# Keys of token batches spread head by head, the token stage's end taken apart, and the last two expert tiles added to their tokens by one-hot products on chip

### Which function is being tuned?

```python
f = fftshift(fft2(images)); power = abs(crop of 192 x 192)      # (64, 3, 192*192)
tokens = einsum('bnf,ef->bne', power sorted by radius in 16 bins, W) + b
h = concat([cls, tokens], 1) + positions                        # (64, 17, 192)
h = layernorm(h + causal_attention(h))                          # 12 heads of 16
# block
x = h + attention(layernorm(h)) @ proj
t = layernorm(x)                                                # 1088 tokens
top_val, top_idx = top_k(t @ gate.T + gate_b, 2)
score = softmax(top_val)
out = sum over the 2 chosen experts e of score_e * (gelu(t @ w1[e].T + b1[e]) @ w2[e].T + b2[e])
return layernorm(h + x + out)
```

### What does the change do?

In the token stage the keys of every batch but the last are spread by six VectorE instructions per half, one per head, instead of one broadcast product; the addition of the token bias to the positions is written as another instruction form; the last step is scaled and joined in halves, each as its gather lands; the last batch's key matmuls go first and signal on their own; the first attention layer's TensorE program starts when the queries are there, while its first scores still wait for the keys; and the last two pairs of bins are written out instead of looped.

In the expert stage, the results of the last two tiles (LAST = 2) are no longer scattered. Instead `late` holds each token's share in those tiles, 36 more products give each place of them its share, VectorE writes one-hot matrices scaled by it (`spread_to`), and TensorE multiplies these with the tiles' results in on-chip memory. The results' region is filled with zeros beforehand, so that entries of the last two tiles read zero. Results that were loaded back are multiplied by their shares and added to the tokens on VectorE, and the last normalisation is on ScalarE. Fillers become fewer in three places.

```diff
             n = BATCH if isinstance(b, int) and b == 0 else P
-            for t in range(4):
+            at_end = isinstance(b, int) and b == PAIRS
+            for t in ((2, 3, 0, 1) if at_end else range(4)):
                 for h in range(2):
                     last = pe.matmul(ps[0:KH, 3 + t // 2, t % 2 * P:t % 2 * P + n], W["wqk"][0:KH + h, h, t * KH:(t + 1) * KH],
                                      batchT[0:KH + h, j % 2, h, 0:n], start=(h == 0), stop=(h == 1))
+                if at_end and t == 3:
...
@@ -585,7 +589,7 @@
         turn(PAIRS, PAIRS)
         busy_work(pe, W, ps[:, 7, :], 1)
         project(PAIRS, PAIRS)
-        busy_work(pe, W, ps[:, 7, :], 3)
+        busy_work(pe, W, ps[:, 7, :], 1)
 
     def program_scalar(act):
...
+            at_end = isinstance(n, int) and n == STEPS - 1
+            act.wait_ge(gathered[j % RING], n // RING * 32 + (16 if at_end else 32))
+            at_least(act, points_done, 2 * (n - SCALED + 1))
             for half in range(2):
-                last = act.activation(scaled[:, j % SCALED, half, :].rearrange("p (d s b) -> p d s b", d=PARTS, s=2),
+                if at_end and half == 1:
+                    act.wait_ge(last_half, 16)
+                act.activation(scaled[:, j % SCALED, half, :].rearrange("p (d s b) -> p d s b", d=PARTS, s=2),
                                       rows[:, j % RING, half, :].rearrange("p (d s b) -> p d s b", d=PARTS, s=2
                                                                            )[:, :, ::-1, :], ACT.Identity,
-                                      scale=swaps[:, 0, bass.ds(2 * n + half, 1)])
...
             first, count = (0, 1) if cls_batch else (2 * b - 1, 2)
             n = count * BATCH
-            dve.wait_ge(batch_mm, b + 1)
+            if isinstance(b, int) and b == PAIRS:
+                dve.wait_ge(last_k, 1)
+            else:
+                dve.wait_ge(batch_mm, b + 1)
             part = ps[0:KH, 4, h * P:h * P + n].rearrange("p (s b) -> p s b", b=BATCH)
-            dve.tensor_tensor(by_position(k_own[:, h], first, count),
-                              part[:, None, :, :].to_broadcast([KH, HPH, count, BATCH]),
-                              W["own"][:, :, None, None].to_broadcast([KH, HPH, count, BATCH]), ALU.mult).then_inc(k_out, 1)
+            if isinstance(b, int) and b == PAIRS:
+                dve.tensor_tensor(by_position(k_own[:, h], first, count),
+                                  part[:, None, :, :].to_broadcast([KH, HPH, count, BATCH]),
+                                  W["own"][:, :, None, None].to_broadcast([KH, HPH, count, BATCH]), ALU.mult).then_inc(k_out, 1)
+            else:
+                for head in range(HPH):
+                    last = dve.tensor_scalar(by_position(k_own[:, h], first, count)[:, head], part, W["own"][:, head, None],
+                                             None, ALU.mult)
+                last.then_inc(k_out, 1)
 
         def join_ends(t):
...
+                dve.wait_ge(scaled_done, 2 * n + half + 1)
                 kept, other = [buf.rearrange("p (c a s b) -> p c a s b", c=CHANNELS, a=2, s=2)
                                for buf in (rows[:, j % RING, half, :], scaled[:, j % SCALED, half, :])]
                 for a in range(2):
                     last = dve.scalar_tensor_tensor(out=points[:, j % SWAPPED, :, :, half, a * HALF_BATCH:(a + 1) * HALF_BATCH],
                                                     in0=kept[:, :, a], scalar=swaps[:, 1, bass.ds(2 * n + half, 1)],
                                                     in1=other[:, :, a], op0=ALU.mult, op1=ALU.add)
-            last.then_inc(points_done, 1)
+                last.then_inc(points_done, 1)
...
             pe.wait_ge(W["pads_set"], 17)
-            qk_complete(pe)
+            pe.wait_ge(W["q_out"], BINS // 2 + 1)
         by_units([(1, scores), (0, project_v), (1, own_values), (2, p_transposes), (3, values), (4, o_transposes)], G + 1)
...
+            eng.wait_ge(y_sent[j], 16 * len(range(j, MT - LAST, 4)))
         at = k * TPAD
...
+    def clear_results(sp):
+
+        sp.wait_ge(W["pads_set"], 17)
+        zeros = W["q"][:, 0, TOKENS:TPAD]
+        n = TOPK * TPAD // KH * (DIM // (TPAD - TOKENS))
+        sp.dma_start(results[0:TOPK * TPAD].rearrange("(p a) (b n) -> p (a b) n", p=KH, n=TPAD - TOKENS),
+                     zeros[:, None, :].to_broadcast([KH, n, TPAD - TOKENS])).then_inc(cleared, 16)
 
...
                            W["row_number"][:, :, :, None].to_broadcast([P, TOPK, TT, MT]), ALU.mult).then_inc(numbers_set, 1)
+        pool.tensor_tensor(late[:, :, :, :], reached[:, :, :, MT - LAST:MT], reached[:, :, :, MT - LAST + 1:MT + 1], ALU.subtract
+                           ).then_inc(member_set, 1)
+        pool.wait_ge(member_set, 2)
+        pool.tensor_tensor(late[:, :, :, :], late[:, :, :, :],
+                           share[:, :, :].rearrange("p t k -> p k t")[:, :, :, None].to_broadcast([P, TOPK, TT, LAST]), ALU.mult
+                           ).then_inc(numbers_set, 1)
...
-        for i in range(MT + 2):
+        pool.wait_ge(cleared, 16)
+        for i in range(MT):
             if i + 4 < MT:
                 gather_rows(i + 4)
-            if i >= 2:
+            if 2 <= i < MT - LAST + 2:
...
         last.then_inc(inverse_mm, 1)
-        busy_work(pe, W, psum[:, 6, :], 4)
+        pe.wait_ge(numbers_set, 2)
+        pe.wait_ge(cwT_done, 3)
+        for t in range(TT):
+            n = tile_rows(t)
+            for k in range(TOPK):
+                last = pe.matmul(psum[:, LATE_BANK, 0:LAST], here[0:n, k, t, :], late[0:n, k, t, :],
+                                 start=(t == 0 and k == 0), stop=(t == TT - 1 and k == TOPK - 1))
+        last.then_inc(inverse_mm, 1)
+        busy_work(pe, W, psum[:, 6, :], 1)
 
...
-        for t in range(TT):
-            pe.matmul(sum_of(t), W["identity"], x_all[:, t, :], start=(t % 3 != 1), stop=False)
         pe.wait_ge(cwT_done, 3)
-        for t in range(TT):
-            pe.matmul(sum_of(t), cwT[:, t * P:(t + 1) * P], W["b2"], start=False, stop=False)
-        busy_work(pe, W, psum[:, 0, :], 2)
-        pe.wait_ge(diag_set, 1)
+        pe.wait_ge(spread_set, LAST)
         for c in range(NC):
-            pe.wait_ge(back_in[c], 16 * TOPK * (2 if c == NC - 1 else 1))
-            for t in range(c * 3, c * 3 + 3):
-                n = tile_rows(t)
-                for k in range(TOPK):
-                    last = pe.matmul(sum_of(t), diag[0:n, k, t, :], back[0:n, t, k, :], start=False, stop=(k == TOPK - 1 and t % 3 != 0))
+            chunk = range(c * 3, c * 3 + 3)
+            for t in chunk:
+                pe.matmul(sum_of(t), cwT[:, t * P:(t + 1) * P], W["b2"], start=(t % 3 != 1), stop=False)
+            for n in range(LAST):
+                if c == 0:
+                    pe.wait_ge(y_done, MT - LAST + n + 1)
+                for t in chunk:
+                    last = pe.matmul(sum_of(t), spread_to[:, n, t, :], y[:, (MT - LAST + n) % 4, :], start=False,
+                                     stop=(n == LAST - 1 and t % 3 != 0))
             last.then_inc(summed, 1)
...
 
-        for k in range(TOPK):
-            for t in range(TT):
-                last = act.activation(diag[:, k, t, :], W["identity"], ACT.Copy, scale=share[:, t, k:k + 1])
-        last.then_inc(diag_set, 1)
-        act.wait_ge(eps_set, 1)
+        load_choice(act, 1)
+        act.wait_ge(W["fills_set"], 2)
         act.activation(unused[:, :], eps[:, :], ACT.Sqrt)
-        load_choice(act, 1)
         for c in range(NC):
             act.wait_ge(stat, 2 * (c + 1))
             var = mv[:, c * 3:c * 3 + 3, 1:2]
             act.activation(var, var, ACT.Sqrt, bias=eps[:, 0:1]).then_inc(rooted, 1)
+            act.wait_ge(powed, 2 * (c + 1))
+            for t in range(c * 3, c * 3 + 3):
+                last = act.activation(normed[:, t, :], x_all[:, t, :], ACT.Identity, scale=mv[:, t, 1:2], bias=shift[:, t, :])
+            last.then_inc(final, 1)
 
     def program_vector(dve):
         attention_done(dve)
         dve.wait_ge(W["in"], W["in_n"])
...
+        dve.tensor_tensor(from_tile[:, :, :], token_f[:, MT - LAST:MT, None].to_broadcast([P, LAST, TT]),
+                          W["multiples"][:, None, :].to_broadcast([P, LAST, TT]), ALU.subtract).then_inc(sh, 1)
+        dve.wait_ge(inverse_mm, 2)
+        dve.tensor_copy(late_share[:, :], psum[:, LATE_BANK, 0:LAST]).then_inc(sh, 1)
 
...
 
-        by_tiles(dve, [(0, place_w1), (2, copy_y)])
-
+        def spread_last(i, j):
+
+            if isinstance(i, int) and 3 <= i < 3 + LAST:
+                dve.wait_ge(sh, 13 + 2 * TOPK)
+                for t in range(TT):
+                    last = dve.tensor_scalar(spread_to[:, i - 3, t, :], W["iota"], from_tile[:, i - 3, t, None],
+                                             late_share[:, i - 3, None], ALU.is_equal, ALU.mult)
+                last.then_inc(spread_set, 1)
+
```

(103 more changed lines are left out.)

### Where does the old version spend its time?

The page is one execution under the profiler, slowest core; times in us unless marked ns, Lnnn a source line. Parts: engine busy times, 40 slices in busy tenths (PEclk is TensorE's granted clock), DMA queues, the critical chain, the costliest instruction groups (busy, mean ns, idle before and its releaser), DMA issues. The chain is left out here.

```text
span 819.9 us, 16886 instructions
## 1 busy us (share of the span) xinstructions
PE 737.2 (90%) x5839; PEld 627.3 (77%) x5840; DVE 545.5 (67%) x1115; ACT 436.6 (53%) x840; POOL 447.4 (55%) x370
## 2 busy tenths in 40 slices
PE   6999999999999970399988988999999999999996
PEld 5788888888888860398888888866667767999995
DVE  5799898999999970566666666589848862222213
ACT  2677777777777781244444444334333313555561
POOL 3477787787777750777777777300370314544320
PEclk9999999999999995599999999999999989999998
DMA  9843446874577885655555555320000691111104
GB/s 246 235 125 120 130 145 175 226 205 140 154 201 215 263 248 118 205 153 148 154 154 151 149 147 151 104 65 2 1 1 2 253 268 48 56 47 51 43 27 125
DMA packets 82445, 111.72 MB, mean 136 GB/s; under 512 B 27258, under 2 KB 61854, under 8 KB 82014
## 3 DMA queue, kind: packets, MB, share of 16 engines
q1 hardware_dynamic: 69358, 75.64, 32.1%
q0 software_dynamic: 11776, 34.62, 14.6%
q10 hardware_dynamic: 1266, 0.86, 0.4%
HBM read 91.04 MB, written 20.06 MB: 135 GB/s over the span
## 5 line engine op out<-in xcount | busy, mean ns | idle before, releaser
L577 PE MATMUL psum<-power,tT 128*128 128x192 f32 x864 | 158.5, 339 | 52.9 <-DVE tT L690 52.5
L577 PEld LDWEIGHTS psum<-power,tT 128*128 128x128 f32 x864 | 144.5, 196 | 64.6 <-issue 41.7
L315 PE MATMUL ps<-dft,fold 112*112 112x97 f32 x1536 | 170.9, 266 | 17.5 <-DVE folded L392 8.0
L315 PEld LDWEIGHTS ps<-dft,fold 112*112 112x112 f32 x1536 | 165.3, 181 | 26.1 <-DVE folded L392 14.7
L518 POOL DMA_INDIRECT rows<-power_table,rank_row x144 | 144.1, 1001 | 61.6 <-issue 42.0
L287 POOL TENSOR_TENSOR ss<-uv 97x388 f32<-97x388 f32 x96 | 117.7, 1247 | 80.5 <-ACT uv L355 80.5
L690 DVE SCALAR_TENSOR_TENSOR tT<-rows,swaps,scaled 128x192 f32<-128x192 f32 x288 | 101.0, 412 | 66.5 <-ACT scaled L628 66.2
L628 ACT ACTIVATE scaled<-rows,swaps 128x384 f32<-128x384 f32 x144 | 80.7, 607 | 119.8 <-DMA rows<-power_table,rank_row 112.6
L392 DVE TENSOR_TENSOR folded<-ps,far 112x388 f32<-112x388 f32 x192 | 98.5, 553 | 14.7 <-ACT far L343 14.7
L409 DVE TENSOR_TENSOR uv<-ps,odd 97x388 f32<-97x388 f32 x192 | 98.5, 554 | 14.3 <-ACT odd L348 12.7
L280 POOL TENSOR_TENSOR fold<-img 112x896 f32<-112x896 f32 x47 | 99.7, 2122 | 13.6 <-DMA img<-in_x 9.2
(11 more groups left out here) (176 smaller groups left out, 924.7 us busy)
## 6 DMA issues: line engine op xcount, KB each, us to landing
img<-in_x SPq DMA_DIRECT2D x48, 784.0 KB, 4.9
power_table<-power SPq DMA_DIRECT2D x16, 576.0 KB
power<-in_w_tok SPq DMA_DIRECT2D x3, 1728.0 KB, 10.4
power_table<-power SPq DMA_DIRECT2D x2, 2328.0 KB
power<-in_w SPq DMA_DIRECT2D x8, 579.0 KB, 8.0
power<-in_w SPq DMA_DIRECT2D x4, 1152.0 KB, 11.9
rows<-power_table,rank_row POOLq DMA_INDIRECT x144, 3.1
expert_inputs<-normed SPq DMA_DIRECT2D x3, 288.0 KB, 2.6
```

What stands on the lines that cost most here:

```text
L315: last = pe.matmul(ps1[0:HALF, j % 2, i, col:col + FREQ], fold[:, j // UPG % FOLD_RING, part, x0:x0 + HALF], dft[:, part * FREQ:(part + 1) ...
L577: last = pe.matmul(ps[:, q % 2, 0:DIM], points[:, j % SWAPPED, c, s].rearrange("p h b -> p (h b)"), wt[:, c, s, chunk, :], start=(chunk == ...
```

### What were the times without the change?

| what | value |
|---|---|
| median of 3 runs | 821.94 us (819.5 to 822.5) |
| the profiled execution | 821.71 us |
| its span in the trace | 819.9 us |
| TensorE busy | 737.2 us, 90% |
| VectorE busy | 545.5 us, 67% |
| GpSimd gathers of the token stage (L518), 144 | 144.1 us, 1001 ns each, about 0.30 us between two |
| points on VectorE (L690), 288 of 128x192 | 101.0 us, four of them in 1.41 us |
| keys spread on VectorE (L665), 16 of 96x768 | 24.0 us, 1.51 us each |
| the third key spread from the end | 524.25 to 525.75 us |
| addition from PSUM on VectorE, 128x192 (L1220) | 348 ns |
| statistics of three tiles (L770, L774) | 0.89 and 0.31 us |
| last scatter of results issued | 797.78 us |
| last three normalisations on VectorE | 815.89 to 817.14 us |
| output's last store issued | 817.58 us |

### What happened to the run time?

The edit hardly moved the run time (+0.41%).

The changed kernel takes 823.44 us (median of 42 runs, 820.60 to 828.52) against 820.98 us for the kernel before in the same session (42 runs, 816.36 to 826.23). The ratio is 1.0041, 95% interval 1.0029 to 1.0052: slower by about 3.4 us of 821 (the two medians are 2.5 us apart). Its profiled execution took 822.51 us, with a span of 820.4 us (before: 821.71 and 819.9).

A forecast was written before the change was run, and what follows sets the result against it. The prediction took a chain with two shortened stretches, token stage end and tail, and a third, the router, that pays: 821.9 - 2.2 - 1.6 + 1.2 = 819.3 us, half a microsecond less giving 818.8; 80% range 814.0 to 823.0.

The forecast's parts named there:

- The end of the token stage: Last projection to first scores: earlier key spread and value projection off the path win 2.4 us, 2.2 in the sum.
- Six key instructions: Token stage, VectorE: 1.7 us against 1.5, within the slack beside GpSimd's gathers; at the end may take back 0.2 us.
- The tail: After the last tile: results loaded back earlier, last normalisations on ScalarE, end near 815.5 against 817.14, 1.6 us won.
- a lighter start: Start of the tail: half a microsecond less, taking the sum from 819.3 to 818.8 us.
- The router: Before the expert tiles: 36 products 4.3 us and two fillers 1.7 against 5.33 for eight; 0.7 us lost, 1.2 with clock.
- a clock that rises later: Router term: about 0.5 us more lost if TensorE's clock rises later.
- The way in which the kernel would be slower: First one or two expert tiles: two-column products leave TensorE at the lower clock, about 826.5 us; slower by over 0.5%: 0.10.

### Why was the prediction wrong?

The forecast was 818.8 us, slightly faster, with an 80% range of 814.0 to 823.0 us, 53% for a change within 0.5% and 10% for slower by more. The kernel took 823.44 us, just above the range, and became 0.41% slower (0.29 to 0.52%): it moved the other way, though by so little that it falls among the 53%.

**The end of the token stage was right.** The forecast had 2.2 us, from the spread of the last keys starting earlier and the value projection leaving the path. From the last batch's first projection matmul to the first scores the traces have 2.3 us less (6.53 before, 4.27 or 4.28 in seven traces), and the kernel with the token part alone measured 0.9958 (0.9943 to 0.9974) of the time before. Six key instructions of 128 columns took 1.72 us together, as forecast, against 1.51 for the one product; GpSimd's gathers paced the stage in both.

**The tail was right in the traces.** The forecast had 1.6 us, from loading the results back earlier and normalising on ScalarE, and 0.5 more for a lighter start. From the last tile's end to the end of the span, the three traces without the new tail have 22.8 us and the five with it 20.7.

**The router was wrong, and that decided the outcome.** The forecast priced the 36 new products at 4.3 us, the time of the 36 products already there, and the whole router term at a loss of 1.2 us, 0.5 of it for a clock that rises later. It was 7.2 us: 4.6 until the first expert tile, 2.6 in the first tiles. With 7.2 in place of 1.2 the forecast's own sum gives 2.9 us slower; the ratio says 3.4. The products took 7.7 us, because TensorE's granted clock had fallen from 2.4 to 1.2 GHz just before them, and they did not raise it: it read 0.52 and 0.50 of full speed through them, through two filler matmuls (2.0 us, forecast 1.7) and through the first tile, where the first layer took 4.1 us instead of 2.2. In the kernel before, eight filler matmuls of 512 columns stood there and brought the clock back in some 3.5 us.

This is the main cause of the slower kernel, and it is shown from both sides (the three times below are from ratios, give or take 2 to 2.5 us). With the products added to a kernel that had only the token part, the time went from 0.9958 to 1.0069 of the time before, 9.1 us; with them taken out of the changed kernel (and the filler put back), it went from 1.0041 to 0.9970, 5.8 us. And with the 36 products left where they were, but each with 128 columns instead of two, it went from 1.0041 to 0.9961, 6.6 us: the clock rose inside them, they took 5.8 us, and the first tile ran at 2.4 GHz. (By the traces the three differences are 7.0, 7.1 and 5.7 us.) A product of two columns needs no longer time by itself: set into the expert loop, the 36 took 4.16 us at 2.4 GHz, but left the clock at 1.2 GHz behind them.

**The step that failed** was to price one stretch at two clocks. The two filler matmuls that remain were taken at the lower clock (1.7 us), and the new products, which stand ahead of them, at the higher one: 4.3 us where they took 7.7. The first tiles at the lower clock, 2.6 us, had at most half a microsecond. The profile before had the answer, in the two groups of filler matmuls around the products of 24 columns:

```profile
670.32 5.32 PE L718 MATMUL psum<-c_all_ones,c_identity 128*128 128x512 f32 x12
676.29 4.30 PE L1422 MATMUL psum<-moe_numbered,tT 128*128 128x24 f32 x36 [0.66 <-POOL moe_numbered L1370]
680.52 5.40 PE L718 MATMUL psum<-c_all_ones,c_identity 128*128 128x512 f32 x8
```

The twelve ahead of the products take 0.44 us each, the eight behind them 0.67. So the clock had fallen there, and filler brought it back. The way in which the kernel would be slower was named (products of two columns in place of filler leave TensorE at the lower clock for the first tiles, about 826.5 us). It is the mechanism that came true, and the forecast gave a kernel slower by over 0.5% one chance in ten.

The Trainium skill, "TensorE: Matmul & The Clock Gate", says in Part 1 ("What's actually happening") that the default is the lower clock and that activity releases it, and under "Why this matters for your kernels" it advises against idle gaps between bursts of matmuls. The trace agrees that activity raises it: in the kernel before, filler took it from 0.50 to 1.00. Having no idle gap was not enough here: TensorE was busy for 4.00 of 4.00 us and 3.70 of 3.70 at clocks of 0.52 and 0.50, and when the products of two columns were set into the expert loop, the clock fell behind them although there was no gap around them. Where the two differ, the measurement decides.

**What stays open.** Adding the products cost 9.1 us, and taking them out gave back 5.8; each difference is uncertain by about 2 us, and the traces say 7.0 to 7.2. Of the tail's gain, one timed comparison shows it (the whole change is 2.3 us under the kernel with the token part and the products alone) and one does not: the changed kernel without the products measured 1.0 us over the kernel with the token part alone, give or take 2.1, where the traces have 2.1 us under. No run was made that settles it. Which products keep the clock up was not measured beyond the kinds that occur in these kernels.

### What carries over to other kernels?

Before filler on TensorE is replaced by useful products, read the granted clock of the stretch and price the products at that clock, and the work behind them at what they leave. Products with few columns were no substitute for filler here. Repeating their moving operand to 128 columns kept all else and gained 6.6 us (5.7 by the traces); the weight loads were busy for 7.69 of the 7.78 us of the narrow products, and the added columns cost no time: at the lower clock nine wide products took 1.8 us, 0.20 each, against 0.21 for a narrow one. Two rows of the same instruction with different mean times (0.44 and 0.67 us) are a sign that the clock changed between them.

### What did the runs show of the hardware that was not expected?

- 36 back-to-back products of 128x128 weights and two columns took 7.7 us (0.21 each) at a granted clock of 0.50 and did not raise it; with 128 columns it rose from 0.50 to 0.98 (mean of the second half) within their own 5.8 us.
- In a loop that had run at 1.00 for 15 us, 36 such products with no gap around them took 4.16 us at 1.00, and the clock behind them was 0.50; it was back some 3.5 us later, within the next tile.
- Behind products of 24 columns the clock fell too: in the kernel before, TensorE was at 1.00 during 36 of them (4.3 us) and at 0.53 in the 2.5 us behind. TensorE had waited 0.66 us just ahead of them, so this row alone doesn't show that the width did it.
- What brings the clock back doesn't always take the same time: the same eight filler matmuls behind the same products had it at 1.00 after some 3.5 us in the kernel before and after some 6 us with the two-column products behind them.
- The untouched spectrum stage ended between 326.4 and 331.4 us in eight traces, a spread larger than any single effect but the products'. The stretch from the first gather to the first scores varied by 3.5 us among seven kernels with the same token stage, so short stretches between neighbouring events, and many timed runs, had to tell the parts apart.
